# Mamba-style scan, fp8 layer, distance attention and channel mix on one core: last chunk in two halves, shares turned by one product, input scale on VectorE

## The edit

From the output projection on, the work is cut into nine pieces: seven whole chunks and two halves of 256 tokens of the last one (`PIECES`, `WIDTH`, `ROWS`). The shares of a piece are turned by one product with the identity into a bank of the ring, which now has eight banks, and ScalarE copies the turned blocks with four calls into a tile that was cleared once and is used by two pieces in turn. The input scale moves from ScalarE to VectorE. The bounds of `SPREAD` move, the scores take their strips in another layout, and the orders of all engines and of the banks are new.

```diff
+HALVED = 1
+PIECES = tuple((c, 0, CHUNK) for c in range(CHUNKS - HALVED)) + tuple(
+    (c, half * CHUNK // 2, (half + 1) * CHUNK // 2) for c in range(CHUNKS - HALVED, CHUNKS) for half in range(2))
+WIDTH = tuple(last - first for _, first, last in PIECES)
+ROWS = tuple(width // P * STRIP for width in WIDTH)
...
-SPREAD = (4, 6, 6, 5)
+SPREAD = (5, 6, 6, 6)
...
-            return [array[:, c, half, :] for c in range(CHUNKS)]
+            return [array[:, c, half, first:last] for c, first, last in PIECES]
...
-        TURN_BANK = 7
-        RING = 7
+        RING = 8
...
-                k_sq_strips = k_sq[c].rearrange("p (g s n) -> p s g n", g=GROUPS, s=STRIPS)
-                for s in range(STRIPS):
-                    mm(in_groups(out[strip(s), 0:P]), half_w[:, :], k_sq_strips[:, s], True, False, True)
+                for s in range(WIDTH[c] // P):
+                    mm(out[strip(s), 0:P], half_w[:, :], k_sq[c][:, s * P:(s + 1) * P], True, False, True)
                 for g in range(GROUPS):
...
             def turn(c):
-
                 pe.wait_ge(prob_done, c + 1)
-                if c == 0:
-                    pe.wait_ge(filled, 2)
-                else:
-                    pe.wait_ge(turned_done, c)
-                for g in range(GROUPS):
-                    for s in range(STRIPS):
-                        cols = slice(g * P + s * STRIP, g * P + (s + 1) * STRIP)
-                        last = mm(bank[TURN_BANK][strip(s), cols], prob[c][strip(s), strip(g)], ident[strip(s), strip(s)],
-                                  True, True, True)
-                last.then_inc(turned_ready, 1)
+                mm(take(("turn", c), turned_done, c + 1)[:, 0:ROWS[c]], prob[c], ident[0:ROWS[c], 0:ROWS[c]]).then_inc(turned_ready, 1)
...
-                    last = mm(out[:, cols], v[c][:, cols], prob_t[c][:, cols])
+                for s in range(WIDTH[c] // P):
+                    cols = slice(s * P, (s + 1) * P)
+                    last = mm(out[:, cols], v[c][:, cols], prob_t[:, c % 2, cols])
...
-            def rescale(c):
-                if c == 0:
-                    act.wait_ge(late_made, 1)
-                act.wait_ge(x1_done, c + 1)
-                nc.scalar.activation(xs[c], x1[c], ACT.Identity, scale=inv_scale[:, 0:1]).then_inc(xs_done, 1)
...
             def keep_turned(c):
+
+                if c == 0:
+                    act.wait_ge(cleared, 1)
+                if c > 1:
+                    act.wait_ge(att_ready, c - 1)
                 act.wait_ge(turned_ready, c + 1)
-                nc.scalar.activation(prob_t[c], bank[TURN_BANK], ACT.Copy).then_inc(turned_done, 1)
+                for g in range(GROUPS):
+                    last = nc.scalar.activation(in_strips(prob_t[strip(g), c % 2, 0:WIDTH[c]])[:, :, strip(g)],
+                                                in_groups(psum_of("turn", c)[strip(g), 0:ROWS[c]]), ACT.Copy)
+                last.then_inc(turned_done, 1)
 
...
-            pipeline((keep_x, (0, 1, None, None, None, 2, 6, 8)), (keep_z, (17, 24, 30, 39, 42, 43, 50, 51)),
-                     (conv_silu, (3, 4, 5, 15, 22, 23, 25, 29)), (steps, (10, 12, 18, 20, 32, 35, 40, 48)),
-                     (sigmoid_gates, (7, 9, 13, 16, 27, 28, 33, 52)), (sigmoids, (11, 14, 19, 21, 34, 37, 47, 49)),
...
-                     (square1, (26, 36, 41, 46, 56, 58, 63, 97)), (inv_std1, (31, 44, 45, 54, 60, 61, 66, 100)),
-                     (inv_std3, (102, 109, 117, 127, 137, 145, 150, 160)),
-                     (gate_sigmoid, (122, 124, 134, 148, 156, 158, 165, 167)),
-                     (inv_std4, (135, 147, 154, 159, 163, 168, 171, 172)))
...
+            pipeline((keep_x, (0, 1, None, None, None, 4, 7, 11)), (keep_z, (2, 17, 27, 31, 46, 47, 49, 50)),
+                     (conv_silu, (3, 5, 14, 15, 28, 29, 33, 34)), (steps, (8, 12, 19, 21, 35, 38, 39, 42)),
+                     (sigmoid_gates, (6, 10, 16, 18, 30, 32, 36, 40)), (sigmoids, (9, 13, 20, 24, 37, 41, 43, 44)),
...
+                     (inv_std1, (25, 26, 52, 55, 59, 60, 75, 105, 129)),
+                     (inv_std3, (81, 92, 109, 118, 121, 128, 137, 159, 171)),
+                     (gate_sigmoid, (113, 116, 141, 145, 146, 161, 162, 164, 176)),
+                     (inv_std4, (138, 140, 155, 157, 167, 172, 173, 177, 179)))
...
-            nc.vector.memset(bank[TURN_BANK], 0.0).then_inc(filled, 1)
...
+            def clear(_):
+                nc.vector.memset(prob_t[:, :, :], 0.0).then_inc(cleared, 1)
...
+            def rescale(c):
+                if c == 0:
+                    dve.wait_ge(late_made, 1)
+                dve.wait_ge(x1_done, c + 1)
+                ts(xs[c], x1[c], inv_scale[:, 0:1], None, ALU.mult).then_inc(xs_done, 1)
```

More of the change, by code:

```diff
@@ L110, in build @@
         entering = sb("entering", [P, HALVES, SEQS])
-        least = sb("least", [P, CHUNKS, GROUPS])
-        exp_sum = sb("exp_sum", [P, CHUNKS, GROUPS])
-        inv_sum = sb("inv_sum", [P, CHUNKS, GROUPS])
+        least = sb("least", [P, len(PIECES), GROUPS])
+        exp_sum = sb("exp_sum", [P, len(PIECES), GROUPS])
+        inv_sum = sb("inv_sum", [P, len(PIECES), GROUPS])
         ident = const[:, C_IDENT:C_IDENT + P]
@@ L124, in build @@
         whole = xT[:, :].rearrange("p (b l) -> p b l", b=SEQS)
+        blocks_of = [(c, slice(first // STRIP, last // STRIP)) for c, first, last in PIECES]
+        places_of = [(c * SPAN + first // SEQS, c * SPAN + last // SEQS) for c, first, last in PIECES]
+        x_parts = [whole[:, :, begin:end] for begin, end in places_of]
         def by_position(ap):
-            return ap.rearrange("p (k b l) -> p k b l", k=BLOCKS, b=SEQS)
+            return ap.rearrange("p (k b l) -> p k b l", b=SEQS, l=BLOCK_SPAN)
         def in_chunk(ap):
@@ L146, in build @@
         step8 = k_ = k_relu = tiles(decay, 0)
-        quant = [t.bitcast(BF16)[:, 0:CHUNK] for t in tiles(decay, 1)]
+        quant = [t.bitcast(BF16)[:, 0:width] for t, width in zip(tiles(decay, 1), WIDTH)]
         k_sq = xr = tiles(decay, 1)
@@ L151, in build @@
         rstd_rows = [t[:, 0:P] for t in sq]
-        x2 = result = [c_gate[:, c, :] for c in range(CHUNKS)]
-        q = prob_t = r = tiles(state, 0)
+        x2 = result = [c_gate[:, c, first:last] for c, first, last in PIECES]
+        q = r = tiles(state, 0)
         q_sq = y3 = y4 = tiles(state, 1)
-        prob = [t[:, 0:P] for t in tiles(xconv, 0)]
+        prob = [t[0:rows, 0:P] for t, rows in zip(tiles(xconv, 0), ROWS)]
         psum = ctx.enter_context(nc.psum_tensor("psum", [P, 8, CHUNK], F32))
@@ L217, in pipeline @@
         def pipeline(*work):
-            turns = [(place, n, CHUNKS - len(places) + i) for n, (_, places) in enumerate(work)
+            turns = [(place, n, max(CHUNKS - len(places), 0) + i) for n, (_, places) in enumerate(work)
                      for i, place in enumerate(places) if place is not None]
@@ L274, in store @@
                 sp.wait_ge(out_done, c + 1)
[L275 to L288, removed]
+                chunk, first, last = PIECES[c]
+                kept = in_chunk(out_t[:, bass.ts(chunk, CHUNK)])[:, :, first // SEQS:last // SEQS]
+                sp.dma_start(kept, in_chunk(result[c])).then_inc(stored, 16)
+            pipeline((keep_rstd1, (8, 9, 19, 24, 27, None, None, None)),
+                     (spread_rstd1, (10, 11, 22, 25, 29, None, None, None)),
+                     (keep_rstd2, (20, 26, 30, 32, 34, 38, None, None)),
+                     (spread_rstd2, (23, 28, 31, 33, 36, 39, None, None)),
+                     (keep_rstd3, (35, 40, 42, 44, 45, 48, None, None)),
+                     (spread_rstd3, (37, 41, 43, 46, 47, 49, None, None)),
+                     (keep_rstd4, (50, 51, 55, 57, 60, 62, None, None)),
+                     (spread_rstd4, (52, 53, 58, 59, 63, 65, None, None)),
+                     (keep_gates, (0, 2, 4, 6, 12, 13, 16, 18)), (spread_gates, (1, 3, 5, 7, 14, 15, 17, 21)),
+                     (store, (54, 56, 61, 64, 66, 67, 68, 69, 70)))
+            sp.wait_ge(stored, 16 * len(PIECES))
         @block.tensor
@@ L420, in out_proj @@
                     pe.wait_ge(late_made, 1)
-                pe.wait_ge(y_done, c + 1)
-                out = by_position(take(("out", c), x1_done, c + 1))
+                chunk, blocks = blocks_of[c]
+                pe.wait_ge(y_done, chunk + 1)
+                out = by_position(take(("out", c), x1_done, c + 1)[:, 0:WIDTH[c]])
                 for h in range(HALVES):
-                    mm(out, w[:, W_CENTRED + h * P:W_CENTRED + (h + 1) * P], y_blocks[:, c, h], h == 0, False)
-                mm(out, centre, x_blocks[:, c], False, True).then_inc(out_ready, 1)
+                    mm(out, w[:, W_CENTRED + h * P:W_CENTRED + (h + 1) * P], y_blocks[:, chunk, h, blocks], h == 0, False)
+                mm(out, centre, x_blocks[:, chunk, blocks], False, True).then_inc(out_ready, 1)
             def variance(n):
@@ L434, in of @@
                     else:
```

(109 more changed lines are left out.)

85 lines of the change are left out of this document (32 added, 53 removed).

## The computation

```python
x = _layernorm(x + ssm(x))        # projection, causal conv of 4 taps, silu, dt = softplus(...), gated linear recurrence, out projection
x = _layernorm(x + fp8_ffn(x))    # x / input_scale rounded to fp8 e4m3, one 128x128 product, bias
x = _layernorm(x + attn(x))       # softmax(-0.5 * |q_t - k_j|^2) over the 8 entries j of one position, times v
x = _layernorm(x + channel_mix(x))# xr, xk = mix(x, x_prev); sigmoid(xr Wr) * (relu(xk Wk)^2 Wv)

# ssm, its core
alpha = jax.nn.sigmoid(dt * 0.1)
gated = (1.0 - alpha) * B_gate * x_conv
_, h = jax.lax.associative_scan(_linrec_combine, (jnp.clip(alpha, 0.01, 0.99), gated), axis=1)
y = (h * C_gate + D * x_conv) * jax.nn.silu(z)
# attn, its core
d2 = jnp.maximum(q2[:, None, :] + k2[None, :, :] - 2.0 * jnp.einsum('tbe,jbe->tjb', q, k), 0.0)
sim = jax.nn.softmax(-0.5 * d2, axis=1)
return jnp.einsum('tjb,jbe->tbe', sim, v)
```

## The kernel as it stood

| | |
|---|---|
| median of 3 runs | 219.58 us (219.58 to 220.02) |
| the profiled execution | 219.72 us, its span 217.9 us |
| busy: TensorE, VectorE, ScalarE | 203.8, 189.0, 186.9 us (94%, 87%, 86% of the span) |
| chain that ended last | TensorE 50%, ScalarE 21%, VectorE 21%, DMA 4%, issue 2% |
| 100 to 140 us: TensorE, VectorE, ScalarE busy | 36.42, 39.54, 34.84 us |
| 140 to 180 us | 37.63, 31.60, 36.14 us |
| 200 to 210 us | 8.97, 7.69, 9.79 us |
| 210 to 218 us | 2.94, 2.75, 3.88 us |
| granted TensorE clock | 0.998 |
| table loads on ScalarE | 35, 1.283 us each |

### Profiler output for the unedited kernel

One profiled execution on the slowest core, in us unless ns is written; L12 is line 12 of the kernel. 1 busy time (PEld: TensorE's weight loads), 2 busy tenths in 40 slices (PEclk: granted clock), 3 DMA queues, 4 the chain that ended last, 5 costly groups with the idle time before them and its releaser, 6 DMA issues.

```text
span 217.9 us, 4306 instructions
## 1 busy us (share of the span) xinstructions
PE 203.8 (94%) x1653; PEld 100.6 (46%) x1658; DVE 189.0 (87%) x332; ACT 186.9 (86%) x315; POOL 0.2 (0%) x4
## 2 busy tenths in 40 slices
PE   7999999999999999999899799899999979999981
PEld 7474444444443444333334465546846554443330
DVE  1699999999999999989999999977887687998762
ACT  2558689969989999999989789569989999999984
POOL 0000000000000000000000000000000000000000
PEclk9999999999999999999999999999999999999999
DMA  6930015132003530020052321010212004104253
GB/s 187 363 132 0 3 36 160 34 93 72 0 0 99 153 88 3 0 83 14 3 146 60 89 57 45 3 49 3 64 36 51 33 23 99 52 11 136 75 224 135
DMA packets 16220, 15.86 MB, mean 73 GB/s; under 512 B 1316, under 2 KB 12216, under 8 KB 16200
## 3 DMA queue, kind: packets, MB, share of 16 engines
q1 hardware_dynamic: 15384, 15.25, 22.9%
q10 hardware_dynamic: 816, 0.34, 0.6%
HBM read 13.41 MB, written 2.17 MB: 72 GB/s over the span
## 4 chain that ended last, share of the span: by engine, by line
PE 50%; ACT 21%; DVE 21%; DMA 4%; issue 2%; SPq 0%; ACTq 0%
PE psum L294 50%; ACT L558 3%; ACT silu_z L648 3%; ACT silu_z L650 3%; ACT L560 2%; DVE decay L877 2%; DVE xconv L873 2%; DMA const<-constants 2%; DVE c_gate L885 2%; ACT silu_z L637 2%; DMA silu_z<-norm_rows_kept 2%; ACT xconv L691 2%; DVE xconv L859 2%; DVE state L855 2%; ACT state L696 2%
## 5 line engine op out<-in xcount | busy, mean ns | idle before, releaser
L294 PE MATMUL psum<-xconv,comb 128*128 128x512 f32 x64 | 28.9, 599 | 0.0
L294 PE MATMUL psum<-xT,w_in 128*128 128x512 f32 (+1 forms) x56 | 25.1, 576 | 0.0
L294 PE MATMUL psum<-silu_z,mean_w 128*32 128x128 f32 (+1 forms) x190 | 20.6, 324 | 1.6 <-ACT silu_z L637 1.3
L802 DVE SCALAR_TENSOR_TENSOR state<-xp,vec,state 128x512 f32<-128x512 f32 x30 | 20.2, 744 | 1.2 <-ACT state L587 1.2
L294 PE MATMUL psum<-xT,decay 128*128 128x512 f32 x48 | 21.3, 594 | 0.0
L831 DVE TENSOR_TENSOR_SCAN state<-decay,state 128x1024 f32<-128x1024 f32 x8 | 18.3, 2292 | 0.3
L294 PEld LDWEIGHTS psum<-xconv,comb 128*128 128x128 f32 x64 | 11.8, 190 | 14.2 <-issue 14.2
L294 PE MATMUL psum<-xconv,w 128*128 128x512 f32 x32 | 16.8, 611 | 0.2 <-DVE xconv L939 0.2
L294 PE MATMUL psum<-c_gate,w 128*128 128x512 f32 x32 | 16.5, 617 | 0.5 <-DVE c_gate L890 0.4
L558 ACT ACT_TABLE_LOAD x13 | 16.7, 1283 | 0.2
L648 ACT ACTIVATE silu_z<-psum,eps 128x128 f32<-128x128 f32 (+1 forms) x32 | 15.1, 472 | 1.6 <-PE psum L294 1.3
(11 more groups left out here) (121 smaller groups left out, 408.6 us busy)
## 6 DMA issues: line engine op xcount, KB each, us to landing
silu_z<-norm_rows_kept SPq DMA_DIRECT2D x21, 256.0 KB, 3.3
b_gate<-gate_rows_kept SPq DMA_DIRECT2D x8, 256.0 KB, 3.4
c_gate<-gate_rows_kept SPq DMA_DIRECT2D x8, 256.0 KB, 4.0
out_t<-c_gate SPq DMA_DIRECT2D x8, 256.0 KB, 2.1
xT<-x_t SPq DMA_DIRECT2D x1, 1536.0 KB, 9.1
w<-weights SPq DMA_DIRECT2D x1, 576.0 KB, 8.8
w<-weights SPq DMA_DIRECT2D x1, 512.0 KB, 4.8
norm_rows_kept<-silu_z SPq DMA_DIRECT2D x21, 2.0 KB
```

The lines of the kernel that those rows point to most:

```text
L294: return nc.tensor.matmul(out, lhs_t, rhs, start=first, stop=last, skip_group_check=open_group)
L802: stt(out=part, in0=xp[:, at % 2, h, :, tap:tap + SPAN], scalar=vec[:, col:col + 1], in1=part, op0=ALU.mult, op1=ALU.add).then_inc(after, 1)
```

## Expected

It took TensorE as the late limit, with the chain of waits mostly along ScalarE. Gains of 2 + 1.5 + 1 + 1 us, less 0.7 of split work on TensorE, made 4.8 us: 214.8 us, range 211.0 to 219.0.

## Timing with the edit

Run time went up by 2.4%.

The changed kernel is slower: 224.86 us (224.58 to 226.19) against 219.80 us, a ratio of 1.024 (95% interval 1.019 to 1.028). The forecast was 214.8 us, with a range from 211.0 to 219.0.

A forecast was written before the change was run, and what follows sets the result against it.

The forecast's parts named there:

- the saving on ScalarE is about 6 us net, of which 1 us counts: Whole span, ScalarE: loads 9.0 us and scalings 5.7 us less, copies about 4 and split calls 5 us more.
- VectorE takes 3.4 us for the scaling and stays under its idle time of 29 us: VectorE, idle about 29 us: eight scalings at 0.42 us, 3.4 us, and about 3 us of split calls should fit.
- TensorE limits the late part, and 2 us fewer turning products count nearly fully: TensorE, busy 94% of the span: turning products of 3.6 us fall to about a third, 2 us less, counting nearly fully.
- the end gets 1.5 us shorter by halves, and another 1 to 1.5 us by overlap: Behind the last y4, 256-token halves save about 1.5 us; their overlap in attention and mixing another 1 to 1.5 us.
- The way to the other side: Last three chunks: VectorE, with scaling and doubled small calls, holds them back; extra 6 us, about 222 us; slower 0.14.

## Review

### Why the prediction was wrong

**The main cause.** The change puts work on the engine that has no slack at the time, twice, and takes it away where there is slack. Turning the shares with one product needs four ScalarE copies a chunk where one was made before (8.5 us for 4.7 in eight chunks), in a stretch that ScalarE works through almost without a gap (58.05 of the 60 us from 150 to 210 us before): with this part alone the kernel took 223.75 us against 219.72 before, and with only two of the four copies (half of the shares left out) 219.81 against 219.87. The input scale on VectorE adds eight calls of 0.48 us, 3.8 us, where VectorE was already busy for 116.14 of the 120 us from 20 to 140 us: with this part alone it took 223.43 us. Both together, in the old order and with a whole last chunk, gave 226.03 us, more than the changed kernel's 224.86. In the changed kernel itself, leaving out two of the four copies gave 222.12 us, so the copies are 2.7 of its 5.1 us. The scaling was not taken out of the changed kernel: that it is the main part of the 2.3 us left is argued from the run in the old order, not shown, and the halves' calls and the new order have a share that no run separates.

**Step: "the saving on ScalarE is about 6 us net, of which 1 us counts".** Most terms were right and their use was wrong. Table loads fell from 35 to 28 as counted, and ScalarE's busy time from 186.9 to 180.7 us. For the copies the forecast took about 4 us, where its own figures (four calls of 0.30 us for one of 0.59, eight times) give 4.9, so that its net was nearer 5; they measured 4.5, and the total met the forecast in part by luck. The failure is that the terms belong to different stretches. Ahead of 140 us ScalarE had 10.8 us less to do, which shows as waiting: five of the seven removed loads, seven of the eight scalings. Behind 140 us it rose from 69.18 to 73.82: the copies were 2.9 us more there, 28 calls for 7, the loads only 2.6 us less, and the halves and moved calls brought most of the rest. Adding a saving from one stretch to a cost in another hid the cost. The Trainium skill (ScalarE: Activation LUTs, What ACT_TABLE_LOAD costs) has 1283 ns for such a load, and the trace agrees on that number. No run took the loads out alone; what the two behind 140 us bought is not shown.

**Step: "VectorE takes 3.4 us for the scaling and stays under its idle time of 29 us".** The idle time was counted over the whole span. From 20 to 140 us it was 3.9 us, and in the kernel with the scaling alone seven of the eight calls fall there. In that run VectorE reached the end of the last recurrence 3.5 us late (144.05 against 140.52 us) after seven scalings of 0.48 us, and stayed 3.3 us late to the last multiply. In the changed kernel six of the seven scalings of whole chunks ran ahead of 140 us; by how much they delay it was not measured. The price of a call was taken from a VectorE call of 0.42 us with constants; with the factor read from a tile it took 0.48. That both are below the 0.69 us of a call of the same size on two tensors in SBUF agrees with the Trainium skill (VectorE: DVE Perf Modes, Mode 2×_2P — use both read ports for one tensor), where an fp32 call with one tensor source in SBUF runs two elements a cycle and one with two tensors cannot.

**Step: "TensorE limits the late part, and 2 us fewer turning products count nearly fully".** In the old order they counted nothing. The kernel before with the one product and two copies had the old time within 0.2%. The products' recorded busy time did not fall by two thirds either: 3.6 us before, 3.5 us as one product a chunk (16 records of 300 ns, two a product). TensorE's 94% busy share was read as a limit, although the forecast itself had seen that the chain of waits runs along ScalarE late in the kernel. From 158.8 to 203.6 us of the kernel before it is ScalarE calls one behind the other, but for one stretch of products:

```profile
181.68 3.83 PE psum L294 x28
...
195.85 0.60 ACT state L696
196.45 0.50 ACT decay L689
196.97 0.63 ACT xconv L691
197.60 0.49 ACT state L696
198.11 1.28 ACT L560
```

**Step: "the end gets 1.5 us shorter by halves, and another 1 to 1.5 us by overlap".** From the end of the last addition ahead of the centring product to the end of the span it was 7.8 us before (210.1 to 217.9) and 6.9 us after (215.9 to 222.8): 0.9 us less. The difference to the 1.5 us is the clock: the last two products ran at half of it and took 1.24 us, where such a pair took 0.71 at full clock, 0.5 us more; by this estimate the end would have been 1.4 us shorter. The overlap is not shown. Two versions of the changed kernel with the last chunk whole took 227.24 and 231.74 us, but the one ended on a spread through DRAM of 5.36 us and the other on late places at half the clock, both products of an order made for halves. The halves also have a price on ScalarE: 180.7 us of busy time in the changed kernel, 175.1 in the first of these versions, where two table loads fewer are needed. Halves and new order together, with the other small changes, lie between 226.03 us and 224.86 us; the two ratios, 1.028 (1.025 to 1.032) and 1.024 (1.019 to 1.028), overlap, so that even their joint gain is not settled.

**The way to the other side** that the forecast named, VectorE held back by the scaling in the rounding chain, was one of the two causes, and 222 us the nearer number. It had been given one chance in seven, and the four copies on ScalarE, the other cause, were not in it.

**The clock** is a small part. At the very end, from 218 us on, it was at 0.50, and the last two products, which stand in the chain of waits, took 0.5 us longer by it (1.24 against 0.71 us for such a pair at 1.00): an estimate of a tenth of the loss. Another fall cost nothing that shows. It fell to half between 111.5 and 115 us of the changed kernel, after TensorE had been busy for only 1.57 of the 3.5 us from 108, and a pair of 512-column products took 1.81 us instead of 1.02; but the chain of waits runs on VectorE there, from 110.8 to 149 us.

### What to carry to other kernels

Where every engine is over 80% busy, sum a change per engine and per stretch, never per engine over the span: ScalarE had 10.8 us less to do ahead of 140 us and 4.6 us more behind it, and the kernel got 5.1 us slower. Take the slack of the receiving engine from the window in which the moved calls run (3.9 us here, not 29). And count the copies that a cheaper product asks for: cutting the copies by two a chunk gave back all 4 us that the turn had cost in the old order, and 2.7 us of the changed kernel; the products themselves gave nothing.

### What the hardware showed beyond that

- The number of partitions bought ScalarE almost nothing: the exp of the scores took 293 ns over 64 partitions x 128 elements and 305 over 128 x 128, and a copy of 32 x 128 took 266. So four quarter copies cost 1.09 us for 0.59.
- The four copies did not overlap either. They start 0.26 to 0.28 us apart, their own length, while a copy of 128x512 elements that takes 0.59 us hands over after 0.48 to 0.50. Why is not known from these runs.
- A table load of 1.28 us is followed by the next call within 0.02 us of its end (the load that starts at 215.02 us, the call at 216.31), and so at every load of both kernels but the first: the switch cost the load alone.
- A VectorE call with one fp32 tensor of 128x512 in SBUF takes 0.42 us with constants and 0.48 us with its factor read from a tile.
- Two products of 256 columns took 0.71 us at a granted clock of 1.00 and 1.24 us at 0.50. Before the clock fell, TensorE had been busy for 0.76 us of the 3 from 214 to 217 us.
